# Filling zero-padded key and query copies by transfers in a decoder layer, instead of by GpSimd products

### What is the reference?

```python
x = _layernorm(x + attn(x))
#   scores = (q @ k.T) / sqrt(8), causal, softmax over s, @ v, output projection
x = _layernorm(x + xattn(x, ctx, ctx))
#   q = _xpos(x @ W_Q), k = _xpos(ctx @ W_K, downscale=True), v = ctx @ W_V
#   sim = (q @ k.T) * decay_mask ; ret = sim @ v
#   ret = (ret - mean) / sqrt(var + eps) per head, * silu(x @ g_w.T + g_b), @ out_w.T + out_b
x = _layernorm(x + ffn(x))
#   out = sum over the top 4 experts of sigmoid gate * relu(x @ keys[e]) @ values[e]
```

### Which lines change?

The weights' columns for queries and keys are permuted so that partition p belongs to head p mod 4 of its group of 32 instead of head (p div 8) mod 4; the rotation's weights and the constant tables follow. All of `k_exp` and three quarters of `q2_exp` (pairs 1 to 3) are no longer computed on GpSimd: both buffers are zeroed once at the start, and in each turn ScalarE issues four transfers, one for each head number j, that copy every fourth partition of `kT` (and four of `q2T`) into block j of the padded copy, in runs of 512 bytes. GpSimd still computes pair 0 of `q2_exp`. ScalarE issues the keys' transfers right behind its copy of `kT`, and the queries' at the end of the joint stage. The score products wait for all four transfers of a copy.

```diff
+                        if p == 0:
+                            wait_apart(pe, consts_in, 16, q2_exp_set, t + 1)
+                        else:
+                            wait_apart(pe, consts_in, 16, q2_exp_in, 64 * t + 64)
-                        wait_apart(pe, consts_in, 16, q2_exp_set, 4 * t + p + 1)
                     if a is not None:
-                        wait_apart(pe, consts_in, 16, k_exp_set, 4 * a + p + 1)
+                        wait_apart(pe, consts_in, 16, k_exp_in, 64 * a + 64)
...
@@ scalar @@
             act.wait_ge(pads_set, 2)
+            act.wait_ge(wide_zeros, 2)
...
+            def spread(src, dst, pairs, done):
+                for j in range(4):
+                    nc.scalar.dma_start(dst[j:P:4, pairs, j, :],
+                                        src[j:P:4, :].rearrange("p (c t) -> p c t", t=P)[:, pairs, :]
+                                        ).then_inc(done, 16)
...
                     act.wait_ge(pe_k, a + 1)
+                    after(act, k_exp_in, 64 * a)
                     run(kT[:, :], B4[:, 2, :], ACT.Copy).then_inc(kT_set, 1)
+                    after(act, pe_pair, 4 * a)
+                    act.wait_ge(kT_set, a + 1)
+                    spread(kT, k_exp, slice(0, PAIRS), k_exp_in)
...
                     values_out(B4[:, 3, :], v2_pad, v2_set, True)
+                if t is not None:
+                    act.wait_ge(q2_set, t + 1)
+                    spread(q2T, q2_exp, slice(1, PAIRS), q2_exp_in)
@@ gpsimd @@
+            gp.memset(k_exp[:, :, :, :], 0.0).then_inc(wide_zeros, 1)
             gp.memset(v_pad[:, :, :, :, :], 0.0).then_inc(pads_set, 1)
             gp.memset(v2_pad[:, :, :, :, :], 0.0).then_inc(pads_set, 1)
+            gp.memset(q2_exp[:, :, :, :], 0.0).then_inc(wide_zeros, 1)
...
-                if a is not None:
-                    pool.wait_ge(kT_set, a + 1)
-                    expand(kT, 0, k_exp, k_exp_set)
-                    expand(kT, 1, k_exp, k_exp_set)
...
                 for p in range(PAIRS):
+                    if g is not None and p == 1:
+                        if e is not None:
+                            pool.wait_ge(h_set[2], e + 1)
+                        pool.wait_ge(x2_set, 4 * g + 4)
                     if a is not None:
                         for n in range(2):
                             ...
-                    if t is not None and p + 1 < PAIRS:
-                        expand(q2T, p + 1, q2_exp, q2_exp_set)
-                    if a is not None and p + 2 < PAIRS:
-                        expand(kT, p + 2, k_exp, k_exp_set)
@@ constants and weights @@
-    rows = (p % HD) // 2
+    rows = (p % 32) // 8
-    pick = ((p // HD) % 4)[:, None] == np.arange(4)[None, :]
+    pick = (p % 4)[:, None] == np.arange(4)[None, :]
+    def heads_inside(a):
+        return a.reshape(D, 4, 4, 8).transpose(0, 1, 3, 2).reshape(D, D)
...
```

More of the change, by code:

```diff
@@ L140, in decoder_layer @@
             "consts_in", "w_in", "w2_in", "experts_in", "bias_in"))
-        zeros_set, pads_set = sem("zeros_set"), sem("pads_set")
+        zeros_set, pads_set, wide_zeros = sem("zeros_set"), sem("pads_set"), sem("wide_zeros")
         gb_set, w_rot, w_mean = sem("gb_set"), sem("w_rot"), sem("w_mean")
@@ L144, in decoder_layer @@
         pe_k, pe_q, kT_set, qT_set = (sem(n) for n in ("pe_k", "pe_q", "kT_set", "qT_set"))
-        pe_v, v_set, k_exp_set = sem("pe_v"), sem("v_set"), sem("k_exp_set")
+        pe_v, v_set, k_exp_in = sem("pe_v"), sem("v_set"), sem("k_exp_in")
         pe_pair, masked, max_set, shifted, exp_set, sum_set, pe_probsT, probsT_set = (sem(n) for n in (
@@ L152, in decoder_layer @@
             "x1b_set", "pe_k2", "k2_set", "pe_q2", "q2_set"))
-        k2_mul, q2_mul, q2_exp_set, pe_v2, v2_set = (sem(n) for n in (
-            "k2_mul", "q2_mul", "q2_exp_set", "pe_v2", "v2_set"))
+        k2_mul, q2_mul, q2_exp_set, q2_exp_in, pe_v2, v2_set = (sem(n) for n in (
+            "k2_mul", "q2_mul", "q2_exp_set", "q2_exp_in", "pe_v2", "v2_set"))
         pe_gate, sw_exp, gsum_set, sw_log, sw_inv, gate_set = (sem(n) for n in (
@@ L673, in _ @@
             for w, wr in ((wq2, wq2r), (wk2, wk2r)):
[L674 to L677, removed]
+                even_odd = w.rearrange("p (n two j) -> p n two j", two=2, j=4)
+                rotated = wr[:, :].rearrange("p (n two j) -> p n two j", two=2, j=4)
+                v.tensor_scalar(rotated[:, :, 0, :], even_odd[:, :, 1, :], -1.0, None, ALU.mult).then_inc(w_rot, 1)
+                v.tensor_copy(rotated[:, :, 1, :], even_odd[:, :, 0, :]).then_inc(w_rot, 1)
             heads = wv2.rearrange("p (h e) -> p h e", e=HD)
@@ L879, in turn @@
                     pool.wait_ge(q2_set, t + 1)
-                    expand(q2T, 0, q2_exp, q2_exp_set)
+                    gp.tensor_tensor(q2_exp[:, 0, :, :],
+                                     q2T[:, 0:P].rearrange("p (a t) -> p a t", a=1).broadcast_to([P, 4, P]),
+                                     head_pick.rearrange("p (a t) -> p a t", t=1).broadcast_to([P, 4, P]),
+                                     ALU.mult).then_inc(q2_exp_set, 1)
                 for p in range(PAIRS):
+                    if g is not None and p == 1:
+                        if e is not None:
+                            pool.wait_ge(h_set[2], e + 1)
+                        pool.wait_ge(x2_set, 4 * g + 4)
                     if a is not None:
@@ L955, in laid_out @@
     w = {n: inputs[n] for n in inputs}
[L956 to L960, removed]
+    def heads_inside(a):
+        return a.reshape(D, 4, 4, 8).transpose(0, 1, 3, 2).reshape(D, D)
+    w_T = np.concatenate([heads_inside(w["L0_attn_q_proj"].T), heads_inside(w["L0_attn_k_proj"].T)] + [
+        w[n].T for n in ("L0_attn_v_proj", "L0_attn_o_proj", "L0_xattn_g_w",
+                         "L0_xattn_out_w", "L0_ffn_expert_sel")], axis=1)
+    w_xpos = np.stack([heads_inside(w["L0_xattn_W_Q"][order].transpose(1, 0, 2).reshape(D, D)),
+                       heads_inside(w["L0_xattn_W_K"][order].transpose(1, 0, 2).reshape(D, D)),
                        w["L0_xattn_W_V"].transpose(1, 0, 2).reshape(D, D)], axis=1)
```

### What does the profiler show before the change?

How to read it: one execution, slowest core, us unless ns; L and a number is a source line. 1 busy time by engine, 2 the same in 40 slices (tenths; PEclk the granted TensorE clock), 3 DMA queues, 4 the chain that set the end, 5 groups by cost and what they waited for, 6 DMA issues and landing times.

```text
span 1004.7 us, 24374 instructions
## 1 busy us (share of the span) xinstructions
PE 884.5 (88%) x9104; PEld 545.8 (54%) x9104; DVE 694.8 (69%) x1674; ACT 471.5 (47%) x1091; POOL 401.6 (40%) x374
## 2 busy tenths in 40 slices
PE   3657668999999999999999999999999999998875
PEld 1334455665665556565656565656556565554543
DVE  2545465878777786868787877868687968864343
ACT  2333455454545465555545454645565454533201
POOL 3234444534443444344444434444444444431000
PEclk9976878999999999999999999999999999999899
DMA  5010106355361809072543617090715335263571
GB/s 185 1 32 2 32 2 135 69 106 108 67 136 35 176 11 199 13 152 59 115 97 73 128 44 167 13 198 10 161 51 124 88 84 107 53 128 79 113 146 45
DMA packets 59474, 89.01 MB, mean 89 GB/s; under 512 B 3376, under 2 KB 22064, under 8 KB 59184
## 3 DMA queue, kind: packets, MB, share of 16 engines
q1 hardware_dynamic: 59440, 88.54, 40.0%
HBM read 83.28 MB, written 5.24 MB: 88 GB/s over the span
## 4 chain that ended last, share of the span: by engine, by line
PE 31%; issue 28%; POOL 22%; ACT 6%; DVE 6%; DMA 5%; SPq 1%; POOLq 0%; DVEq 0%; ACTq 0%
POOL probs L889 10%; PE expert_sum L322 5%; POOL q_exp L856 5%; DMA gate_bc<-gate_rows 4%; PE four L485 2%; POOL k_exp L856 2%; POOL q2T L878 2%; PE third L403 2%; DVE row_max L781 2%; DVE probs L777 2%; ACT probs L616 2%; PE hid L314 2%; POOL x1b_tok L905 1%; PE four L284 1%; PE four L432 1%
## 5 line engine op out<-in xcount | busy, mean ns | idle before, releaser
L322 PE MATMUL expert_sum<-hidden,vals_sb 128*128 128x512 f32 x512 | 262.2, 594 | 0.0
L889 POOL TENSOR_TENSOR probs<-probs,row_max 128x512 f32<-128x512 f32 x128 | 133.5, 1043 | 312.1 <-DVE row_max L781 312.1
L709 DVE SCALAR_TENSOR_TENSOR hidden<-hid,gate_bc 128x512 f32<-128x512 f32 x256 | 174.8, 684 | 95.8 <-PE hid L316 62.2
L314 PE MATMUL hid<-x2T_hi,keys_hi 128*128 128x512 f32 x256 | 151.4, 591 | 11.9 <-DVE hidden L709 10.7
L610 ACT ACTIVATE probs<-probs 128x512 f32<-128x512 f32 x64 | 40.4, 632 | 240.9 <-POOL probs L889 240.9
L485 PE MATMUL four<-const,probs 128*128 128x128 f32 x512 | 89.8, 308 | 48.7 <-DVE simT L785 19.9
L777 DVE TENSOR_TENSOR probs<-four,const 128x512 f32<-128x512 f32 x128 | 87.6, 684 | 56.2 <-PE four L367 40.0
L322 PEld LDWEIGHTS expert_sum<-hidden,vals_sb 128*128 128x128 f32 x512 | 96.7, 189 | 22.8 <-issue 1.0
L485 PEld LDWEIGHTS four<-const,probs 128*128 128x128 f32 x512 | 60.0, 152 | 80.4 <-ACT probs L616 31.0
L316 PE MATMUL hid<-x2T_hi,keys_lo 128*128 128x512 f32 x256 | 101.1, 395 | 0.0
L315 PE MATMUL hid<-x2T_lo,keys_hi 128*128 128x512 f32 x256 | 100.5, 392 | 0.0
(11 more groups left out here) (114 smaller groups left out, 1426.6 us busy)
## 6 DMA issues: line engine op xcount, KB each, us to landing
gate_bc<-gate_rows SPq DMA_DIRECT2D x32, 1024.0 KB, 16.2
gate_bc<-gate_rows SPq DMA_DIRECT2D x64, 256.0 KB, 4.6
gate_bc<-gate_rows SPq DMA_DIRECT2D x32, 512.0 KB, 8.7
xT<-in_x_T SPq DMA_DIRECT2D x16, 256.0 KB, 17.3
cT<-in_ctx_T SPq DMA_DIRECT2D x16, 256.0 KB, 11.0
x_tok<-in_x SPq DMA_DIRECT2D x16, 256.0 KB, 11.3
out<-out_tok SPq DMA_DIRECT2D x16, 256.0 KB, 2.3
gate_bc<-in_keys_T SPq DMA_DIRECT2D x1, 1024.0 KB, 9.5
```

The costliest lines, as they stand in the source:

```text
L314: mm(HB[k % 2][:, :], hi, x2T_hi[:, :], start=True, stop=False)
L322: mm(Y[:, :], vals_sb[:, k, :], hidden[k % 4][:, :], start=(k == 0), stop=(k == BLOCKS - 1)).then_inc(pe_y, 1)
L709: v.scalar_tensor_tensor(out=hidden[k % 4][:, :], in0=HB[k % 2][:, :], scalar=0.0, in1=gate_bc[:, k, :], op0=ALU.max, op1=ALU.mult).then_i ...
L889: gp.tensor_tensor(s, s, top, ALU.subtract).then_inc(shifted, 1)
```

### What were the times without the change?

| | |
|---|---|
| time, median of 3 runs | 1005.29 us (1003.73 to 1005.9) |
| the profiled execution | 1006.52 us, its span 1004.7 us |
| TensorE busy in the span | 884.5 us (88%) |
| VectorE busy | 694.8 us (69%) |
| ScalarE busy | 471.5 us (47%) |
| GpSimd busy | 401.6 us (40%) |
| DMA, one hardware queue | 88.54 MB, 40.0% of 16 engines' span |

### What was predicted before the run?

TensorE, busy 52.8 of a steady turn's 55.0 us, was taken to pace it. No gain from GpSimd, about 0.3 us lost in each of 15 turns (+5 us): 1010 us expected, 8 times in 10 between 1000 and 1040.

### What happened to the run time?

Run time went up by 3.2%.

The changed kernel takes 1037.06 us (1036.53 to 1037.45, 4 runs) against 1005.18 us (1003.73 to 1005.9, 4 runs) for the kernel before: a ratio of 1.0319, 95% interval 1.0301 to 1.0337. It is slower by 31.9 us. The profiled execution took 1036.93 us, its span is 1034.7 us.

What follows compares the result with a forecast made beforehand.

Steps and rivals of the forecast that it cites:

- the right sign and a sixth of the size: Whole kernel: 1010 us expected; slower by over 0.2% had a chance of 0.57, faster by over 0.2% 0.18.
- No gain in a steady turn from the freer GpSimd: Steady turn: removing seven of eight GpSimd expansions, about 1.04 us each, gains nothing, as few stand in anybody's way.
- Four issues cost 1.6 us, up to 2.4: ScalarE's four transfer issues: 0.39 us each as on SyncE, thus 1.6 us, up to 2.4 if dearer.
- The queries' issues fall into a wait of ScalarE's: Query transfers: their issues fall into the 5.31 us in which ScalarE waits anyway.
- ScalarE's idle gaps of 1.30 and 0.61 us in the joint stage absorb most of a delay of about 2 us, so 0.3 us come through in a turn and +5 us in all: Key issues ahead of ScalarE's x2T_hi, ret_sq and qT: gaps eaten, about 0.3 us in each of 15 turns, +5 us.
- the 0 to 1 that the prediction allowed: Joint stage: the delay of about 2 us pushes x1T, and with it the rotated queries, by 0 to 1 us.
- If their transfers land behind others, the queries come 1 to 3 us late, up to +45 us: Query landing: just in time on a queue of their own; behind other transfers 1 to 3 us late, up to +45 us.
- the room upwards: Upper tail of the range to 1040 us: queries landing late behind other transfers, up to +45 us.
- The keys have until the first score products to land, and on a queue of their own make it: Key landing: issued near 491, they have until 503.9 to land; on a queue of their own they just make it.

### Why the prediction had the right sign and a sixth of the size

**The main cause.** The kernel became 31.9 us slower mainly because ScalarE, whose work in the joint stage (projections, rotations, norms) others wait for, issues the four key transfers of a turn ahead of that work. The four issues take 2.56 us. With the very same transfers issued by SyncE the kernel took 1015.88 us instead of 1037.06, and with the keys' copies made by GpSimd again 1011.64. With SyncE issuing and four copies of ScalarE's that nothing reads in place of the issues it took 1031.78. With the queries' copies made by GpSimd in both, the step from ScalarE to SyncE as issuer took the kernel from 1034.54 to 1006.42 us. In the steady turns the joint stage grew from 15.74 to 17.48 us and the turn by the same amount; ten such turns went from 550.5 to 567.9 us, and with the keys' copies back on GpSimd they took 550.7.

**No gain in a steady turn from the freer GpSimd: right.** GpSimd's busy time fell from 401.6 to 292.5 us, and the pair stages, where most of its products went, kept their lengths to 0.03 us. Putting three of the products back in each turn, in place of the queries' transfers, changed the time from 1037.06 to 1034.54 us. GpSimd's waits for row maxima grew from 312.1 to 397.2 us instead.

**Four issues cost 1.6 us, up to 2.4: too low.** The prediction took the 0.39 us of SyncE's load of x_tok. The issues of this kernel's new transfers took 0.63 us each on ScalarE and 0.61 when SyncE issued them, close to the gate rows' 0.61. The gate rows would have been the better guide, and with the wait for the end of the copy of the keys ahead of the issues, ScalarE's next instruction, the copy x2T_hi, started 3.0 us later than before. The queries' issues fall into a wait of ScalarE's, as the prediction said: it is 5.31 us long in both kernels.

**ScalarE's idle gaps of 1.30 and 0.61 us in the joint stage absorb most of a delay of about 2 us, so 0.3 us come through in a turn and +5 us in all: the step that failed.** What came through was 1.74 us a turn, not 0.3. Only the gap of 1.30 us was eaten. The other was no room at all: in it ScalarE waits for VectorE's shift, which waits for ScalarE's own rstd, so it moves along with the delay, and it grew from 0.61 to 1.28 us. The direct part of the loss is 0.83 us, inside the 0 to 1 that the prediction allowed, and was taken too near its lower end. The other 0.91 us wasn't in the prediction at all: the late x2T_hi pushed two GpSimd products, x2T_lo and ret_gate, later, and ret_gate then ran at the moment when VectorE's shift of the norm was due. The shift took 1.08 us, with 0.16 where no GpSimd product stood beside it, and ended with ret_gate, and the norm's output waited for it. With ret_gate held back until the shift was done, and nothing else altered, the joint stage took 16.57 us instead of 17.48 and the kernel 1026.16 us, 10.9 us less. The trace of before had the hint: there the shift took 0.41 us, ending with GpSimd's k_exp at 493.66.

The Trainium skill, "SBUF — State Buffer", section "Who interferes with whom", says that a VectorE instruction with two inputs in SBUF contends with a GpSimd instruction that reads SBUF, that the port pair they share is an exclusive lock, and that the order of issue decides who is blocked. The shift has two such inputs (moments and rstd), ret_gate reads SBUF, and the traces agree: 1.08 us with ret_gate started 0.23 us earlier, 0.16 without it.

**If their transfers land behind others, the queries come 1 to 3 us late, up to +45 us: not in this kernel, but real.** In the changed kernel the queries land just in time, 8.6 us after their issue by the median; TensorE's own idle time for them is 2.8 us in all. Two things together brought the wait out: a short joint stage, which asks for the queries earlier, and the key transfers of the same turn. With SyncE issuing the keys and the joint stage at its old length, pair 0 took 10.07 us instead of 9.14, TensorE waited 14.5 us for the queries in all, and the kernel stayed 11.3 us above the one before. With the same key transfers but the joint stage held long by ScalarE's extra copies it waited 3.2 us, and with the joint stage short but the keys' copies on GpSimd 5.6 us. With SyncE issuing the keys and the queries back on GpSimd the kernel took 1006.42 us. So a second loss was in part hidden behind the first. How the key transfers delay the queries, by their own traffic or by the gate rows that SyncE then issues later, was not tried.

The measured time lies inside the 1000 to 1040 us that the prediction gave, but that is luck: the room upwards stood for the queries' landing, and the loss came from the issues and the held shift.

**The keys have until the first score products to land, and on a queue of their own make it: right.** They landed 6.2 us after their issue by the median, and in the steady turns no score product waited for them. The Trainium skill, "DMA: Bandwidth & Descriptors", section "Issuing engines are not separate DMA queues", says that spreading issues over engines saves only the issue time, which is usually small relative to the DMA itself. The trace agrees on the ratio, 0.63 us of issue to 6.2 us of landing. Here it was the small one that cost: the landing was hidden, the issue was paid on a path.

What stays open: the loss outside the ten steady turns, 12.6 us of the 30.0 in the profiled executions, was read from the traces and not tried by itself, and the 2 us that are left with ScalarE free of issues were not taken apart.

### What carries over to other kernels?

An issue of a transfer is work of the engine that issues it: count it with the dearer of the issues that the trace shows (here 0.61 us against 0.39), at the place in that engine's order where it stands, and look for an engine that waits there anyway. An idle gap is room for a delay only if what ends it doesn't itself wait for the delayed engine. A delay can also move another engine's instruction onto a short one that is on the path; look in the trace for instructions that take several times their usual length and end with a neighbour's. When one wait is taken away, look at what was hidden behind it before counting the gain.

### What did the runs show of the hardware?

A VectorE instruction on 4 columns took 1.08 us instead of 0.16 when a GpSimd product of 128x512 had started 0.23 us before it, and it ended with that product; the profile shows this as a long busy VectorE instruction, not as a wait.

An issue took 0.60 to 0.64 us in steady turns on ScalarE for 64 KB or 48 KB in runs of 512 bytes, about as much as SyncE's for gate rows of 256 to 1024 KB (0.61 by the median), while SyncE's load of 256 KB of x_tok took 0.39. The bytes alone didn't set it.

The keys' four transfers landed 3.9 us after their issue by the median when SyncE issued them in the middle of its gate rows, and 6.2 us when ScalarE issued them on its own queue beside the same traffic.
